# Last stage of a graph attention layer as one unrolled block over groups of five node tiles

**Trace summary.** How to read it: one execution, slowest core, us unless ns; L and a number is a source line. 1 busy time by engine, 2 the same in 40 slices (tenths; PEclk the granted TensorE clock), 3 DMA queues, 4 the chain that set the end, 5 groups by cost and what they waited for, 6 DMA issues and landing times. The chain is left out here.

```text
span 3402.4 us, 46710 instructions
## 1 busy us (share of the span) xinstructions
PE 2523.4 (74%) x13323; PEld 1876.0 (55%) x13323; DVE 2327.2 (68%) x5588; ACT 1251.8 (37%) x4625; POOL 1438.7 (42%) x1404
## 2 busy tenths in 40 slices
PE   6666666257777777342993488888888869999997
PEld 3545545134545544132773355555555558889997
DVE  8766666289999999347773299999999962022221
ACT  1000000016666666401220166666666632233332
POOL 0677777266656554000000155545555403434432
PEclk9956666568988889775996699999999969999999
DMA  4343333767666666411000445444544452222223
GB/s 110 79 113 88 88 88 93 46 223 218 206 201 205 204 201 157 91 30 27 1 1 4 125 140 143 134 141 137 142 138 138 129 155 87 64 53 38 36 38 65
DMA packets 263912, 371.97 MB, mean 109 GB/s; under 512 B 115207, under 2 KB 176533, under 8 KB 263346
## 3 DMA queue, kind: packets, MB, share of 16 engines
q0 software_dynamic: 91456, 234.61, 26.1%
q1 hardware_dynamic: 139950, 129.91, 14.2%
q10 hardware_dynamic: 32260, 4.51, 1.3%
HBM read 334.75 MB, written 37.20 MB: 109 GB/s over the span
## 5 line engine op out<-in xcount | busy, mean ns | idle before, releaser
L1418 POOL DMA_INDIRECT g_rows<-h_d,src x416 | 403.3, 969 | 969.7 <-SPq L1365 588.0
L1082 POOL DMA_INDIRECT a_strip<-kv_d,src x416 | 404.6, 972 | 305.7 <-DVE x L1218 131.8
L332 POOL DMA_INDIRECT rec_d<-o_rec_in,o_place x392 | 399.9, 1020 | 219.8 <-issue 113.0
L1106 ACT ACTIVATE x<-a_strip,x 128x64 f32<-128x64 f32 x1664 | 408.4, 334 | 138.3 <-PE a_psv L1151 138.2
L1151 PE MATMUL a_psv<-x 128*125 128x260 f32 x832 | 290.4, 454 | 125.2 <-DVE agg L1248 115.0
L1500 PE MATMUL g_psa<-g_msg,g_hot 128*125 128x256 f32 x832 | 253.1, 430 | 123.6 <-DVE g_msg L1596 123.6
L1500 PEld LDWEIGHTS g_psa<-g_msg,g_hot 128*125 128x125 f32 x832 | 148.8, 199 | 262.0 <-DVE g_msg L1596 148.5
L1151 PEld LDWEIGHTS a_psv<-x 128*125 128x125 f32 x832 | 143.9, 206 | 205.5 <-DVE agg L1248 176.0
L416 PE MATMUL o_ps_base<-o_run,o_lo_hot_t 125*128 125x26 f32 x782 | 162.8, 360 | 120.7 <-DVE o_run L546 120.7
L1453 ACT ACTIVATE g_msg<-g_vec,g_en 128x192 f32<-128x192 f32 x416 | 155.1, 443 | 210.0 <-DVE g_vec L1582 210.0
L2369 DVE TENSOR_TENSOR e_w1s<-e_psy,e_room 128x256 f32<-128x256 f32 x56 | 23.8, 425 | 291.3 <-PE e_psy L2572 291.3
(11 more groups left out here) (423 smaller groups left out, 5347.2 us busy)
## 6 DMA issues: line engine op xcount, KB each, us to landing
a_row<-rows_d SPq DMA_DIRECT2D x104, 256.0 KB
o_row<-dst_rows_d SPq DMA_DIRECT2D x98, 256.0 KB, 4.3
o_row_lo<-lo_rows_d SPq DMA_DIRECT2D x98, 128.0 KB, 4.6
e_w<-in_L_ffn_W1p SPq DMA_DIRECT2D x8, 1024.0 KB
e_w<-in_L_ffn_W2p SPq DMA_DIRECT2D x8, 1024.0 KB
a_strip<-kv_d,src POOLq DMA_INDIRECT x416
g_rows<-h_d,src POOLq DMA_INDIRECT x416
rec_d<-o_rec_in,o_place POOLq DMA_INDIRECT x392
```

Of the source, the lines that this page charges most:

```text
L332: pool.indirect_dma_start(out=m.rec_d[:, :], out_offset=bass.IndirectOffsetOnAxis(ap=place[s % RP][:, u:u + 1], axis=0), in_=rec_in[:, U * ...
L1082: pool.indirect_dma_start(out=strip[:, lane.start + u, place:place + 2, :].rearrange("p a d -> p (a d)"), out_offset=None, in_=m.kv_d[:, : ...
L1106: act.activation(msg[b][:, u, h, 0:HD], strip[:, lane.start + u, place, h * HD:(h + 1) * HD], ACT.Copy, scale=w[:, k * U + u, h:h + 1])
L1418: pool.indirect_dma_start(out=rows[r][:, u, 64:576], out_offset=None, in_=m.h_d[:, :], in_offset=bass.IndirectOffsetOnAxis(ap=m.src[:, s * ...
```

**Timings so far.**

| | us |
|---|---|
| median of 3 runs (lowest to highest) | 3396.8 (3395.88 to 3397.6) |
| the profiled execution's own time | 3404.09 |
| its span in the trace | 3402.4 |
| TensorE busy | 2523.4 (74%) |
| VectorE busy | 2327.2 (68%) |
| ScalarE busy | 1251.8 (37%) |
| GpSimd busy | 1438.7 (42%) |

**Task.**

```python
def _layernorm(x, axis=-1, eps=1e-05):
    m = jnp.mean(x, axis=axis, keepdims=True)
    v = jnp.var(x, axis=axis, keepdims=True)
    return (x - m) / jnp.sqrt(v + eps)
...
    # in _L0_gnn_ref; node_features are the normalised rows of x
        agg = jax.ops.segment_sum(w[:, :, None] * V[src], dst, num_segments=N)
        deg = jax.ops.segment_sum(jnp.ones((src.shape[0],), jnp.float32), dst, num_segments=N)
        msgs = jnp.where(deg[:, None, None] > 0, agg, V)
        out = msgs.reshape(N, H * D) @ Wo + bo
        x = out + node_features
        mu = jnp.mean(x, axis=-1, keepdims=True)
        var = jnp.var(x, axis=-1, keepdims=True)
        return (x - mu) / jnp.sqrt(var + 1e-05) * gamma + beta
```

**Modification.** The six stages become one, `build_back`, with its loops unrolled. v and x are loaded by groups, each with a semaphore of its own. The normalised rows aren't stored and loaded again: ScalarE makes them from x with mean and rstd that the sorting stage now leaves in SBUF. GpSimd multiplies v by the mask of nodes without edges, adds bo to the normalised rows, and adds beta to x. TensorE transposes and multiplies units of two, two and one tiles, with two PSUM banks for each. VectorE adds the product to the row, takes the statistics of each tile, and works out the scales by groups; ScalarE normalises; VectorE multiplies by gamma and adds to x. The four small loads are all issued by ScalarE at the stage's start.

```diff
-        mean = sb("mean", [P, NT, 2])
-        rstd = sb("rstd", [P, NT])
+        mean, rstd = m.mean, m.rstd
+        total = sb("total", [P, NT])
...
-                if s == NORM + 16:
-                    sp.wait_ge(s_norm, NT)
-                    for p in PARTS:
-                        sp.dma_start(rows(m.n_d)[p, :, :], m.h[p, :, :]).then_inc(s_out, 16)
...
-            sp.wait_ge(s_out, 16 * len(PARTS))
...
-                ch(dve.tensor_tensor(mean[:, :, 0], stats[:, :, 1], stats[:, :, 4], ALU.subtract))
-                ch(dve.tensor_tensor(mean[:, :, 0], mean[:, :, 0], mean[:, :, 0], ALU.mult))
+                ch(dve.tensor_tensor(mean[:, :], stats[:, :, 1], stats[:, :, 4], ALU.subtract))
+                ch(dve.tensor_tensor(mean[:, :], mean[:, :], mean[:, :], ALU.mult))
                 ch(dve.tensor_tensor(rstd[:, :], stats[:, :, 2], stats[:, :, 5], ALU.add))
                 ch(dve.tensor_scalar(rstd[:, :], rstd[:, :], 1.0 / D, EPS, ALU.mult, ALU.add))
-                ch(dve.scalar_tensor_tensor(rstd[:, :], mean[:, :, 0], 0.25, rstd[:, :], ALU.mult, ALU.add))
-                ch(dve.tensor_tensor(mean[:, :, 1], stats[:, :, 1], stats[:, :, 4], ALU.add))
-                ch(dve.tensor_scalar(mean[:, :, 0], mean[:, :, 1], 0.5, None, ALU.mult))
+                ch(dve.scalar_tensor_tensor(rstd[:, :], mean[:, :], 0.25, rstd[:, :], ALU.mult, ALU.add))
+                ch(dve.tensor_tensor(total[:, :], stats[:, :, 1], stats[:, :, 4], ALU.add))
+                ch(dve.tensor_scalar(mean[:, :], total[:, :], 0.5, None, ALU.mult))
 
             def normalise(j):
-                dve.tensor_scalar(m.h[:, j, :], m.x[:, j, :], mean[:, j, 0:1], rstd[:, j:j + 1],
+                dve.tensor_scalar(m.h[:, j, :], m.x[:, j, :], mean[:, j:j + 1], rstd[:, j:j + 1],
                                   ALU.subtract, ALU.mult).then_inc(s_norm, 1)
 
...
+@stage
+def build_back(nc, m, a, rows, vec, half):
+
+    UNITS = 3
+    RT = 3
+    A_STEPS, B_STEPS = 5, 4
+    with ExitStack() as ctx:
+        sem = Sems(nc, ctx)
+
+        def sb(name, shape, dt=F32):
+            return ctx.enter_context(nc.sbuf_tensor(f"b_{name}", shape, dt))
+
+        wo = sb("wo", [128, 2, D])
+        bo, gamma, beta = [sb(n, [P, D]) for n in ("bo", "gamma", "beta")]
+        rd, dz = [sb(n, [P, NT, H]) for n in ("rd", "dz")]
+        nmr0 = sb("nmr0", [P, NT])
+        v, nb, y = [sb(n, [P, NT, D]) for n in ("v", "nb", "y")]
+        slot = [sb(f"slot{b}", [P, G, D]) for b in range(2)]
+        rt = [sb(f"rt{r}", [128, 2, 2, P]) for r in range(RT)]
+        st = sb("st", [P, NT, 6])
+        mv, rs, nmr = [sb(n, [P, NT]) for n in ("mv", "rs", "nmr")]
+        ps_t = [ctx.enter_context(nc.psum_tensor(f"b_pst{b}", [128, 512], F32)) for b in range(2)]
+        ps_o = [ctx.enter_context(nc.psum_tensor(f"b_pso{b}", [128, 512], F32)) for b in range(2)]
...
+        block = ctx.enter_context(nc.Block())
+        DIVIDED, SHIFTED = 3, 4
+        hd = lambda ap: ap.rearrange("p u (h d) -> p u h d", h=H)
+
+        def group(g):
+            return slice(g * G, (g + 1) * G)
+
+        def tiles(g, i):
+            return range(g * G + 2 * i, g * G + min(2 * i + 2, G))
+
+        @block.sync
+        def _(sp):
+            v_rows = m.kv_d.rearrange("(j p) c -> p j c", p=P)[:, :, 0:D]
+            for g in range(NG):
+                for p in PARTS:
+                    sp.dma_start(m.x[p, group(g), :], rows(a["x"])[p, group(g), :]).then_inc(s_x[g], 16)
+                for p in PARTS:
+                    sp.dma_start(v[p, group(g), :], v_rows[p, group(g), :]).then_inc(s_v[g], 16)
+
+        @block.gpsimd
+        def _(pool):
+            pool.wait_ge(s_c, 64)
+            pool.wait_ge(s_div, DIVIDED)
+            for g in range(NG):
+                pool.wait_ge(s_v[g], 16 * len(PARTS))
+                pool.tensor_tensor(hd(v[:, group(g), :]), hd(v[:, group(g), :]),
+                                   dz[:, group(g), :, None].to_broadcast([P, G, H, HD]), ALU.mult).then_inc(s_vz, 1)
+                pool.wait_ge(s_n, g + 1)
+                pool.tensor_tensor(nb[:, group(g), :], nb[:, group(g), :], bo[:, None, :].to_broadcast([P, G, D]), ALU.add
+                                   ).then_inc(s_nb, 1)
+                pool.tensor_tensor(m.x[:, group(g), :], m.x[:, group(g), :], beta[:, None, :].to_broadcast([P, G, D]),
+                                   ALU.add).then_inc(s_xb, 1)
+
+        @block.tensor
+        def _(pe):
+            def turn(g, i):
+                q = UNITS * g + i
+                pe.wait_ge(s_prep, g + 1)
+                if q >= 2:
+                    pe.wait_ge(s_ht, q - 1)
+                for n, j in enumerate(tiles(g, i)):
+                    for k in range(2):
+                        to = (2 * n + k) * 128
+                        last = pe.transpose(ps_t[q % 2][:, to:to + P], slot[g % 2][:, j - g * G, k * 128:(k + 1) * 128],
+                                            m.ident[0:P, 0:P])
+                last.then_inc(s_tr, 1)
+
+            def product(g, i):
+                q = UNITS * g + i
+                pe.wait_ge(s_ht, q + 1)
+                if q >= 2:
+                    pe.wait_ge(s_e, q - 1)
+                for n in range(len(tiles(g, i))):
+                    for k in range(2):
+                        last = pe.matmul(ps_o[q % 2][0:P, n * D:(n + 1) * D], rt[q % RT][:, n, k, :], wo[:, k, :],
+                                         start=k == 0, stop=k == 1)
+                last.then_inc(s_mm, 1)
+
+            units = [(g, i) for g in range(NG) for i in range(UNITS)]
+            turn(*units[0])
+            pe.wait_ge(s_c, 64)
+            for q, unit in enumerate(units):
+                if q + 1 < len(units):
+                    turn(*units[q + 1])
+                product(*unit)
+
+        @block.scalar
+        def _(act):
+            def node_rows(g):
+                act.wait_ge(s_x[g], 16 * len(PARTS))
+                for j in range(g * G, (g + 1) * G):
+                    last = act.activation(nb[:, j, :], m.x[:, j, :], ACT.Identity, bias=nmr0[:, j:j + 1],
+                                          scale=m.rstd[:, j:j + 1])
+                last.then_inc(s_n, 1)
+
+            def turned(g, i):
+                q, n = UNITS * g + i, len(tiles(g, i))
+                act.wait_ge(s_tr, q + 1)
+                if q >= RT:
+                    act.wait_ge(s_mm, q - RT + 1)
+                act.activation(rt[q % RT][:, 0:n, :, :],
+                               ps_t[q % 2][:, 0:n * 256].rearrange("p (n k c) -> p n k c", k=2, c=128)[:, :, :, 0:P],
+                               ACT.Copy).then_inc(s_ht, 1)
+
+            def root(g):
+                act.wait_ge(s_a, A_STEPS * g + A_STEPS)
+                act.activation(rs[:, group(g)], rs[:, group(g)], ACT.Sqrt).then_inc(s_sq, 1)
+
+            def normalised(g):
+                act.wait_ge(s_b, B_STEPS * g + B_STEPS)
+                for j in range(g * G, (g + 1) * G):
+                    last = act.activation(y[:, j, :], y[:, j, :], ACT.Identity, bias=nmr[:, j:j + 1],
+                                          scale=rs[:, j:j + 1])
+                last.then_inc(s_yn, 1)
+
+            act.dma_start(bo[:, :], vec(a["L0_gnn_bo"])).then_inc(s_c, 16)
+            act.dma_start(wo[:, :, :], half(a["L0_gnn_Wo"])).then_inc(s_c, 16)
+            act.dma_start(beta[:, :], vec(a["L0_gnn_beta"])).then_inc(s_c, 16)
+            act.dma_start(gamma[:, :], vec(a["L0_gnn_gamma"])).then_inc(s_c, 16)
+            act.wait_ge(s_div, SHIFTED)
+            node_rows(0)
+            for g in range(NG):
+                for i in range(UNITS):
+                    turned(g, i)
+                if g + 1 < NG:
+                    node_rows(g + 1)
+                if g:
+                    normalised(g - 1)
+                root(g)
+            normalised(NG - 1)
+
+        @block.vector
+        def _(dve):
+            ch = Chain(dve, s_div)
+            ch(dve.tensor_scalar(dz[:, :, :], m.agg[:, :, :, HD], 0.0, None, ALU.is_equal))
+            ch(dve.tensor_tensor(rd[:, :, :], m.agg[:, :, :, HD], dz[:, :, :], ALU.add))
+            ch(dve.reciprocal(rd[:, :, :], rd[:, :, :]))
+            assert ch.n == DIVIDED
+            ch(dve.scalar_tensor_tensor(nmr0[:, :], m.mean[:, :], -1.0, m.rstd[:, :], ALU.mult, ALU.mult))
+            assert ch.n == SHIFTED
+
+            def prepare(g):
+                if g >= 2:
+                    dve.wait_ge(s_tr, UNITS * (g - 1))
+                dve.tensor_tensor(hd(slot[g % 2][:, :, :]), m.agg[:, group(g), :, 0:HD],
+                                  rd[:, group(g), :, None].to_broadcast([P, G, H, HD]), ALU.mult).then_inc(s_mult, 1)
+                dve.wait_ge(s_mult, g + 1)
+                dve.wait_ge(s_vz, g + 1)
+                dve.tensor_tensor(slot[g % 2][:, :, :], slot[g % 2][:, :, :], v[:, group(g), :], ALU.add
+                                  ).then_inc(s_prep, 1)
+
+            def evict(g):
```

(148 more changed lines are left out.)

**After the run.** Change in run time: -1.6%.

| | before | after |
|---|---|---|
| median, us | 3396.3 (3384.7 to 3397.6, 4 runs) | 3340.8 (3334.6 to 3343.9, 4 runs) |
| the profiled execution's own time, us | 3404.09 | 3334.64 |
| its span, us | 3402.4 | 3332.9 |
| the layer's last stages, us | 160.6 | 109.3 |

The ratio is 0.9837, 95% interval 0.9818 to 0.9856: 55.6 us faster by the medians. The stage is measured from its first DMA issue to the first VectorE instruction of the next stage: 1404.01 to 1564.65 before, 1396.33 to 1505.67 after, so 51.3 us are saved inside it.

A forecast was written before the change was run, and what follows sets the result against it. VectorE was taken to bind from its first eviction at 1428 to near 1486, an 82 us stage instead of 160.6; 78.6 us saved less 6.6 kept back gave 72 saved, so 3325 us, within 3308 to 3346.

The forecast's parts named there:

- the 72 us that were forecast: First graph layer's last stages: 160.6 us cut to 82 us, 78.6 saved, less 6.6 us kept back.
- That the stage had no overlap and would start on a fifth of its loads: End of first graph layer: nothing overlaps in its 160.6 us; the change lets group 0 start after a fifth of the bytes.
- That the bytes stay the same: Loads of the layer's last stages: the change keeps the bytes, whose transfer of v and h took 33.1 us.
- That the first fifth lands after a fifth of the transfer's 33.1 us, so 8.5 us into the stage: Loads at the stage's start: 33.1 / 5 = 6.6 us, so group 0 starts near 1412.5.
- That four GpSimd passes of 3.5 us and 1.5 us more lie before the first eviction: VectorE's first eviction: its second preparation, needing the fourth GpSimd pass, comes first: 1412.5 + 14 + 1.5 = 1428.
- The 2.9 us that the prediction worked out: One GpSimd pass: engines differ by 1.96 times, so 2.9 us instead of the assumed 3.5, ending 2 us sooner.
- That VectorE binds from there on, 58 us to the end: From 1428: five groups of 11.3 us less two preparations, 50.5 us, plus 4 us semaphore gaps and 3 us ScalarE; end near 1486.
- That 6.6 us cover both engines slowing each other and late code: In the stage: 6.6 us kept back for VectorE and GpSimd slowing each other and unrolled code coming in late.
- That GpSimd might be too slow: GpSimd passes over 9.5 us: fifteen in series fill 143 us; at 10.5 us each, about 3408 us. Slower kernel: chance 0.03.
- That the rest keeps its times: Work before and after the stage keeps its times; the dropped store of normalised rows was off the path.

**Why the kernel got 55.6 us faster, and not the 72 us that were forecast.**

**The measured outcome.** The change takes 51.3 us out of the stage, which shrinks from 160.6 to 109.3 us. VectorE's time there tells how. Its idle time falls from 83.7 to 27.3 us: waits for TensorE from 36.6 to 2.8 us, the largest piece, and waits for loads from 43.0 us (31.5 for v and h, and 5.7 and 5.8 at the barriers behind two rounds of small loads) to one of 15.8 us. Letting work start on the first fifth of the loads is 16.3 us of the stage's saving: with all five groups waited for, the stage took 125.6 us. VectorE's own work falls by 20.6 us, from 76.9 to 56.3 us, since ScalarE and GpSimd took passes. Against these 56.4 + 20.6 us stand 25.7 us by which VectorE's remaining instructions were lengthened. The waits decide, not the work handed to GpSimd: with GpSimd's three passes given back to VectorE, it was busy for 78.6 us, more than before, and the stage still took only 101.5 us.

The wait for TensorE before the change, and the same place after it:

```profile
1482.84 2.35 PE L846 MATMUL ps_t_wo<-ident,rows_wo 125*128 125x125 f32 x10 [7.80 <-DVE rows_wo L2737]
...
1484.98 5.96 PE L856 MATMUL ps_o_wo<-wo,rows_t_wo 128*125 128x256 f32 x20
```

```profile
1454.93 3.77 PE L797 MATMUL b_pso<-b_wo,b_rt 128*125 128x256 f32 x8 [8.70 <-ACT b_rt L823]
...
1458.92 2.13 PE L797 MATMUL b_pso<-b_wo,b_rt 128*125 128x256 f32 x8
...
1460.89 0.68 DVE L879 TENSOR_TENSOR b_y<-b_pso,b_nb 125x512 f32<-125x512 f32 x1
```

Before, a group's product stood in TensorE's order behind the transposes of the next group, and these waited for VectorE's preparation; so VectorE sat idle for both, 8.19 us up to its eviction at 1490.97. After, a group's first unit is multiplied while VectorE is still at work for other groups, and its eviction starts without a wait. The change does two things that can bring this, units of two tiles in two pairs of buffers, and preparation two groups ahead instead of one. No run separates them, so their shares stay open.

**What ate the rest: GpSimd holding VectorE up.** This is the main cause of the shortfall. Instructions of 125x5 elements that take 0.17 us took up to 2.80 us and ended within 0.03 us of GpSimd's pass in each of three cases in a row. With GpSimd's passes left out the stage took 85.2 us; with passes of the same shape added again, reading v and writing tiles that nobody reads, it took 109.4 us, against 109.3 us in the changed kernel. So it is neither the small steps themselves nor a wait for GpSimd's results. And with the three passes given back to VectorE the stage took 101.5 us: handing work to GpSimd made the stage 7.8 us longer than keeping it. That is read from one profiled execution of each; the whole kernels, 3340.8 and 3329.9 us, have intervals that overlap.

The Trainium skill, SBUF — State Buffer, section SBUF: two separate sides, calls the port pair of the two engines "an exclusive lock, not a bandwidth split", held for a whole instruction; the end times above agree. It names as the VectorE side of the lock operations in a 2-port performance mode and those with two SBUF inputs, the latter only against a GpSimd operation that reads SBUF, as all of GpSimd's do here; the trace agrees on the second (1.80 to 2.80 us) and on evictions from PSUM being left alone (0.41 us). A TENSOR_SCALAR held for 2.19 us would fall under the first, but no run here shows its mode.

**The forecast step by step.** The prediction gave 3325 us within 3308 to 3346; 3340.8 us lies inside, the saving being 16 us smaller than forecast. Its stage was 82 us, or 88.6 us with a reserve of 6.6 us; the measured stage is 20.7 us longer than the latter, and 4.3 us came back outside the stage.

- *That the stage had no overlap and would start on a fifth of its loads*: right in kind. *That the bytes stay the same*: true of what is waited for (v and x together took 33.4 us with all groups waited for, v and h 33.1 us before), not of the stage, which moved 10.3 MB before, x included, and 7.1 MB after. *That the first fifth lands after a fifth of the transfer's 33.1 us, so 8.5 us into the stage* (6.6 us for the fifth and 1.9 us that it doesn't account for): wrong. VectorE and GpSimd were released at 17.5 us, when the last of four small loads landed, which had been left out of this term. Nor were the small loads all: with them first in line they were there after 9.6 us, but v's first group only after 15.4 us, and the stage shrank by 3.1 us. A fifth of the bytes took far more than a fifth of the time. That the groups issued behind it slow the first one would fit, but no run held them back, so it is not shown.
- *That four GpSimd passes of 3.5 us and 1.5 us more lie before the first eviction*: the distance of 15.5 us came out exactly (17.5 to 33.0 us), by accident. An undisturbed pass takes 2.33 us (mask) or 2.9 us (addition); those before the first eviction took 2.33, 4.12, 4.14 and 3.57 us, since they collided with VectorE's: 14.2 us in all instead of 10.5. The 3.5 us assumed for a pass was wrong for one alone and right on average for these four. The 2.9 us that the prediction worked out for it from the Trainium skill's GPSIMD Engine Reference, section 3.1, agrees with the undisturbed addition.
- *That VectorE binds from there on, 58 us to the end*: the work was sized rightly, its disturbance was not. 76.3 us passed, of which 18.3 us are lengthened small steps; 58.0 us are left. With GpSimd's passes left out, this stretch took 59.0 us (1426.04 to 1485.05).
- *That 6.6 us cover both engines slowing each other and late code*: this is the term that failed most. VectorE was lengthened by 25.7 us: 7.4 us ahead of the first eviction, where GpSimd's passes set the pace and lost 3.7 us themselves, and 18.3 us after it, on VectorE's own path. Late code has little room: the waits that the profile names make up 24.7 of VectorE's 27.3 idle us, and none is for code. The prediction treated the collision as a slowdown to be covered by a small reserve. Here it is a hold for the length of a GpSimd pass, and it fell on the smallest instructions, because GpSimd's passes of a group start just as VectorE does its last evictions (1445.72 against 1445.94 in the group looked at).
- *That GpSimd might be too slow*: a pass of over 9.5 us was named as the way to a slower kernel; the passes took 2.3 to 4.1 us.
- The late start (9.0 us) and the lengthened steps after it (18.3 us) are the 27.3 us between the forecast stage without the reserve (82 us) and the measured 109.3 us.
- *That the rest keeps its times*: the medians differ by 4.3 us more than the stage does. In the profiled executions the stage began 7.7 us earlier and the part behind it was 10.5 us shorter, but the profile of the kernel before lies 7.8 us above its median, and the start of the stage varied from 1395.5 to 1401.2 us over the changed kernel and its five variants. What of it belongs to the change, such as the store of the rows that is gone, stays open.

**What to carry to other kernels.**

Price an offload to GpSimd by what it holds up, where both engines read SBUF: add its busy time to that of VectorE's passes over SBUF operands, as if both ran on one engine, and count as overlapped only VectorE's waits and what it does from PSUM or as statistics. Here 22.4 us on VectorE beat 44 us on GpSimd by 7.8 us. Look in the profile for instructions that are far too long for their shape and end together with another engine's: they are waits that no wait view lists. Loads cut into groups let work start early (16.3 us here), but don't price the first group as its share of the bytes: v's first fifth was there after 15.4 us even with the small loads out of the way, where 8.5 us had been forecast. Count the small constants too: issued beside the large loads they came after 17.5 us, ahead of them after 9.6 us.

**What the runs showed of the hardware that was not expected.**

- A VectorE instruction of five elements per partition can be busy for 2.80 us while GpSimd runs one pass of 2.88 us; three in a row each lost to the next GpSimd pass.
- The hold works both ways: GpSimd's additions took 4.12 and 4.14 us beside VectorE's large passes and 2.9 us otherwise, while VectorE's took 3.65 to 4.18 us instead of 1.49.
- BATCH_NORM_STATS2 (0.43 us) and additions with one operand in PSUM (0.41 us) ran at their usual times beside GpSimd; a TENSOR_SCALAR of SBUF to SBUF was held for 2.19 us.
- Four small loads of 0.65 MB, issued by ScalarE beside the bulk loads, were complete after 17.5 us; issued by SyncE ahead of them, after 9.6 us.
